# Input loads ahead of stores in the sequence stages, and the first front ahead of the decay spreading in the axis stages

### What is the reference?

```python
# layer 0, and layer 3 with a projection, norm and silu behind it: a scan over all tokens, state 128 x 16
def step(hc, inp):
    dA_t, dBx_t, C_t = inp              # exp(dt*A), dt*B*x, C
    hc = hc * dA_t + dBx_t
    return hc, einsum('bds,bs->bd', hc, C_t)
out = (ys + xc * Dp) * silu(z) @ out_proj.T     # plus a residual

# layer 1: once along columns (h), once along rows (w), sequences of 64, 192 channels, 96 states
dA = einsum('bld,dn->bldn', delta, clip(-exp(clip(A_log, -5, 5)), -5, 5))
c = exp(minimum(reverse_cumsum_of_later(dA), 15.0))
x = cumsum(delta * u * B * c, axis=1) / (c + 1e-06)
y = einsum('bldn,bln->bld', x, C) + u * D
# layer 2: a small convolution that filters the image
```

### Which lines change?

In both sequence stages a tile's input load is issued one step earlier in the sync queue, in front of the wait for a finished sum and its store; the loop is one turn shorter and the last turns are written out. In the axis stages the weight loads are shared by the queues of the sync engine and ScalarE; the first input load waits only for its buffer to be cleared; `s_go` is raised before the decay is sliced and spread; and the 16 slices of the spread decay are made inside the first front, 7 by VectorE, 3 by GpSimd and 6 by ScalarE, with TensorE waiting for all three (`s_dec`) in front of the first exponent matmul.

```diff
@@ -348,17 +348,24 @@
                 for p in range(2):
                     load_input(p, p)
                     load_residual(p, p)
-                with sync.Fori(0, TILES // 2 - 1) as m:
+                sync.wait_ge(s_xz, 1)
+                load_input(2, 0)
+                with sync.Fori(0, TILES // 2 - 2) as m:
                     for p in range(2):
                         i = m * 2 + p
-                        sync.wait_ge(s_xz, i + 1)
-                        load_input(i + 2, p)
+                        sync.wait_ge(s_xz, i + 2)
+                        load_input(i + 3, 1 - p)
                         sync.wait_ge(s_done, i + 1)
                         store(i)
                         load_residual(i + 2, p)
-                for i in (TILES - 2, TILES - 1):
+                for i in range(TILES - 4, TILES):
+                    if i + 3 < TILES:
+                        sync.wait_ge(s_xz, i + 2)
+                        load_input(i + 3, 1 - i % 2)
                     sync.wait_ge(s_done, i + 1)
                     store(i)
+                    if i + 2 < TILES:
+                        load_residual(i + 2, i % 2)
                 sync.wait_ge(s_out, 16 * (TILES + 1))
 
             @block.vector
@@ -767,6 +774,7 @@
 
...
+        s_pad, s_clip, s_asel, s_dec = (sem(tag + n) for n in ("input_cleared", "a_clipped", "a_pieces", "decay_made"))
...
@@ -834,19 +842,11 @@
                 def ld(dst, src):
                     sp.dma_start(dst, src).then_inc(s_w, 16)
                 ld(ident[:], ident_in)
-                ld(inT, w["inT"])
-                ld(upT, w["upT"])
-                ld(dtT, w["dtT"])
-                ld(taps, w["taps"].rearrange("k (j d) -> k j d", j=JB).partition_broadcast(128))
                 for i in range(8):
                     ld(am[16 * i:16 * i + 16].rearrange("p (m n) -> p m n", n=NX),
                        w["alog"].rearrange("(m d) n -> d m n", d=16))
                 for g in range(2):
                     q = slice(64 * g, 64 * g + 64)
-                    ld(down2[:, q], w["down"])
-                    ld(outw2[:, :, g, :], w["outw"].rearrange("e (j d) -> e j d", j=JB))
-                    ld(xpr2[:, :, g, :], w["xpr"].rearrange("r (j d) -> r j d", j=JB))
-                    ld(xpT[q], w["xpT"].rearrange("(j d) n -> d j n", j=JB))
                     ld(cols[q], w["cols"].rearrange("(j d) n -> d j n", j=JB))
                     ld(bn[q], w["bn"])
                     ld(brow[:, :, q], w["rows"].rearrange("r (j d) -> j r d", j=JB))
@@ -868,8 +868,9 @@
                             dst = xt3[q, half * NSEQ:(half + 1) * NSEQ, HIST:HIST + SEQ]
                         sp.dma_start(dst, src).then_inc(s_xt, 16)
 
+                sp.wait_ge(s_pad, 1)
+                load_x(place(0), 0)
                 sp.wait_ge(s_go, 1)
-                load_x(place(0), 0)
                 with sp.Fori(0, NT2 // 8) as m:
                     for k in range(8):
                         F = m * 8 + k
@@ -898,7 +899,8 @@
                     k[0] += 1
                     ins.then_inc(s_prep, 1)
                     dve.wait_ge(s_prep, k[0])
-                for big in (inw, inz, wdt, wbc, wo, xt):
+                v.memset(xt[:], 0.0).then_inc(s_pad, 1)
+                for big in (inw, inz, wdt, wbc, wo):
                     v.memset(big[:], 0.0)
                 v.memset(mask[:], 1.0)
                 v.memset(consts[:, 0:1], C_BIAS)
@@ -906,6 +908,7 @@
...
                 dve.wait_ge(s_w, 16 * NW)
+                v.tensor_scalar(am, am, -5.0, 5.0, ALU.max, ALU.min).then_inc(s_clip, 1)
...
@@ -941,23 +944,25 @@
...
-                v.tensor_scalar(am, am, -5.0, 5.0, ALU.max, ALU.min).then_inc(s_aexp, 1)
-                dve.wait_ge(s_aexp, 3)
...
-                for d in range(16):
-                    last = v.tensor_scalar(decay[:, :, :, d], asel.rearrange("p (m n) -> p m n", n=NX), low4[:, d:d + 1],
-                                           None, ALU.mult)
-                step(last)
                 for m, (s, n) in enumerate([(s_r, 2), (s_wd, 2), (s_add, UN), (s_res, 1), (s_e, 2 * GRP), (s_go, 1)]):
                     v.memset(mark[:, m:m + 1], 0.0).then_inc(s, n)
+
+                def a_pieces():
+                    dve.wait_ge(s_aexp, 2)
+                    step(v.tensor_scalar(am, am, 5.0, None, ALU.min))
...
+                    v.scalar_tensor_tensor(asel, around, pick[:, 2:3], asel, ALU.mult, ALU.add).then_inc(s_asel, 1)
+                    dve.wait_ge(s_asel, 1)
+
+                def make_decay(d):
+                    return v.tensor_scalar(decay[:, :, :, d], asel.rearrange("p (m n) -> p m n", n=NX),
+                                           low4[:, d:d + 1], None, ALU.mult)
 
...
@@ -1021,8 +1026,14 @@
                             rbuf[:, ch % 2, (n + m) % 16, :], ALU.mult, ALU.mult)
                     ins.then_inc(s_wd, 1)
 
+                a_pieces()
                 make_xc(0, 0)
+                for d in range(3):
+                    make_decay(d)
                 prefix(0)
+                for d in range(3, 7):
+                    last = make_decay(d)
+                last.then_inc(s_dec, 1)
                 make_gate(0, 0)
                 product(0, 0, 0, 3)
                 product(0, 0, 1, 3)
@@ -1052,12 +1063,25 @@
             @block.scalar
             def _(act):
                 a = nc.scalar
+
+                def ld(dst, src):
+                    act.dma_start(dst, src).then_inc(s_w, 16)
+                ld(inT, w["inT"])
+                ld(upT, w["upT"])
+                ld(dtT, w["dtT"])
+                ld(taps, w["taps"].rearrange("k (j d) -> k j d", j=JB).partition_broadcast(128))
+                for g in range(2):
+                    q = slice(64 * g, 64 * g + 64)
+                    ld(down2[:, q], w["down"])
+                    ld(outw2[:, :, g, :], w["outw"].rearrange("e (j d) -> e j d", j=JB))
+                    ld(xpr2[:, :, g, :], w["xpr"].rearrange("r (j d) -> r j d", j=JB))
+                    ld(xpT[q], w["xpT"].rearrange("(j d) n -> d j n", j=JB))
                 act.wait_ge(s_prep, 1)
                 act.wait_ge(s_w, 16 * NW)
                 a.activation(bsc[:, 3:4], bn[:, 3:4], ACT.Ln, bias=consts[:, 2:3]).then_inc(s_ac, 1)
                 act.wait_ge(s_ac, 1)
                 a.activation(bsc[:, 3:4], bsc[:, 3:4], ACT.Exp, scale=-0.5).then_inc(s_aexp, 1)
-                act.wait_ge(s_aexp, 2)
+                act.wait_ge(s_clip, 1)
                 a.activation(am, am, ACT.Exp).then_inc(s_aexp, 1)
                 act.wait_ge(s_go, 1)
 
@@ -1142,9 +1166,14 @@
                 parts(1)
                 log(0)
                 bc_copy(2, 0)
+                act.wait_ge(s_asel, 1)
                 piece1(0)
                 piece2(0)
                 sig_z(3)
+                for d in range(10, 16):
+                    last = a.activation(decay[:, :, :, d], asel.rearrange("p (m n) -> p m n", n=NX), ACT.Identity,
+                                        scale=low4[:, d:d + 1])
+                last.then_inc(s_dec, 1)
                 for j in range(2):
                     c_group(0, 0, j, False)
                 for j in range(2):
@@ -1260,6 +1289,10 @@
                 suffix(0)
                 remainder(0)
                 piece3(0)
+                for d in range(7, 10):
+                    last = nc.gpsimd.tensor_scalar(decay[:, :, :, d], asel.rearrange("p (m n) -> p m n", n=NX),
+                                                   low4[:, d:d + 1], None, ALU.mult)
+                last.then_inc(s_dec, 1)
                 for T, par, half, first, last in bodies(pool):
                     F, q = T + 1, 1 - par
                     for U in range(48):
@@ -1413,6 +1446,7 @@
                     gate_proj(0, 3, j)
                 turn_dx(0, None)
                 pe.wait_ge(s_lt[0], 128)
+                pe.wait_ge(s_dec, 3)
                 for ch, j in ((0, 0), (0, 1), (0, 2), (1, 0), (1, 1)):
                     for b in range(2):
                         fill(0, 0, ch, j, b)
```

More of the change, by code:

```diff
@@ L942, in _ @@
                 step(v.tensor_tensor(bsc[:, 1:2], bn[:, 1:2], bsc[:, 2:3], ALU.subtract))
-                v.tensor_scalar(am, am, -5.0, 5.0, ALU.max, ALU.min).then_inc(s_aexp, 1)
-                dve.wait_ge(s_aexp, 3)
[L946 to L954, removed]
-                for d in range(16):
-                    last = v.tensor_scalar(decay[:, :, :, d], asel.rearrange("p (m n) -> p m n", n=NX), low4[:, d:d + 1],
-                                           None, ALU.mult)
-                step(last)
                 for m, (s, n) in enumerate([(s_r, 2), (s_wd, 2), (s_add, UN), (s_res, 1), (s_e, 2 * GRP), (s_go, 1)]):
                     v.memset(mark[:, m:m + 1], 0.0).then_inc(s, n)
+                def a_pieces():
+                    dve.wait_ge(s_aexp, 2)
+                    step(v.tensor_scalar(am, am, 5.0, None, ALU.min))
+                    step(v.tensor_copy(around, am))
```

(8 more changed lines are left out.)

### Where does the old version spend its time?

The page is one execution under the profiler, slowest core; times in us unless marked ns, Lnnn a source line. Parts: engine busy times, 40 slices in busy tenths (PEclk is TensorE's granted clock), DMA queues, the critical chain, the costliest instruction groups (busy, mean ns, idle before and its releaser), DMA issues. The chain is left out here.

```text
span 19112.1 us, 290534 instructions
## 1 busy us (share of the span) xinstructions
PE 16120.1 (84%) x60280; PEld 8249.4 (43%) x60280; DVE 17478.0 (91%) x48304; ACT 13984.3 (73%) x18454; POOL 15672.6 (82%) x10820
## 2 busy tenths in 40 slices
PE   5786888888888888888688888888888888887666
PEld 2333444444444444444344444444444444442222
DVE  3888999999999999999899999999999999996666
ACT  4665777777777777777577777777777777772566
POOL 2665888888888889888699999999999999984555
PEclk8998999999999999999899999999999999998888
DMA  1001000000000000000000000000000000000000
GB/s 33 14 13 14 11 11 10 10 10 11 11 11 11 11 11 11 11 11 11 12 11 11 11 11 11 11 11 11 11 11 11 11 11 11 11 9 22 11 11 10
DMA packets 778298, 228.57 MB, mean 12 GB/s; under 512 B 747760, under 2 KB 750476, under 8 KB 776332
## 3 DMA queue, kind: packets, MB, share of 16 engines
q1 hardware_dynamic: 776332, 206.79, 8.3%
HBM read 143.66 MB, written 62.97 MB: 11 GB/s over the span
## 5 line engine op out<-in xcount | busy, mean ns | idle before, releaser
L1238 POOL TENSOR_TENSOR h_sm<-h_sm,h_wr 128x768 f32<-128x768 f32 x2944 | 5399.7, 1834 | 695.6 <-DVE h_wr L1018 610.2
L1238 POOL TENSOR_TENSOR w_sm<-w_sm,w_wr 128x768 f32<-128x768 f32 x2944 | 5398.5, 1834 | 502.5 <-DVE w_wr L1018 405.0
L1402 PE MATMUL w_pz<-w_xr,w_tri 128*128 128x384 f32 x9984 | 4461.3, 530 | 787.3 <-DVE w_wr L1018 620.9
L1402 PE MATMUL h_pz<-h_xr,h_tri 128*128 128x384 f32 x9984 | 4436.6, 527 | 767.6 <-DVE h_wr L1018 603.5
L1018 DVE SCALAR_TENSOR_TENSOR h_wr<-h_pz,h_bct,h_rbuf 128x192 f32<-128x192 f32 x11776 | 4253.3, 408 | 181.3 <-PE h_pz L1402 180.8
L1018 DVE SCALAR_TENSOR_TENSOR w_wr<-w_pz,w_bct,w_rbuf 128x192 f32<-128x192 f32 x11776 | 4242.2, 408 | 99.2 <-PE w_pz L1402 98.7
L992 DVE SCALAR_TENSOR_TENSOR h_xr<-h_cbuf,h_bct,h_pdx 128x192 f32<-128x192 f32 x9984 | 3635.8, 405 | 73.5 <-issue 32.9
L992 DVE SCALAR_TENSOR_TENSOR w_xr<-w_cbuf,w_bct,w_pdx 128x192 f32<-128x192 f32 x9984 | 3634.5, 405 | 74.1 <-issue 33.1
L1114 ACT ACTIVATE h_cbuf<-h_pe_e,h_consts 128x1024 f32<-128x1024 f32 x2304 | 2525.7, 1112 | 1541.6 <-PE h_pe_e L1390 1341.2
L1114 ACT ACTIVATE w_cbuf<-w_pe_e,w_consts 128x1024 f32<-128x1024 f32 x2304 | 2526.4, 1112 | 1493.9 <-PE w_pe_e L1390 1295.8
L1137 ACT ACTIVATE w_rbuf<-w_pe_e,w_consts 128x1024 f32<-128x1024 f32 x2304 | 2476.3, 1113 | 0.0
(11 more groups left out here) (362 smaller groups left out, 20130.6 us busy)
## 6 DMA issues: line engine op xcount, KB each, us to landing
h_lt<-pieces_s SPq DMA_DIRECT2D x512, 96.0 KB, 4.4
w_lt<-pieces_s SPq DMA_DIRECT2D x512, 96.0 KB, 4.3
pieces_s<-h_pieces SPq DMA_DIRECT2D x384, 48.0 KB, 2.1
pieces_s<-w_pieces SPq DMA_DIRECT2D x384, 48.0 KB, 2.1
h_xt<-first_s SPq DMA_DIRECT2D x34, 128.0 KB, 5.5
w_xt<-first_s SPq DMA_DIRECT2D x34, 128.0 KB, 3.1
m_u<-hn_s SPq DMA_DIRECT2D x32, 128.8 KB, 2.7
m_u<-slots_s SPq DMA_DIRECT2D x32, 128.8 KB, 2.6
```

The lines of the kernel that those rows point to most:

```text
L1238: tt(sm[:, g], sm[:, g], wr[:, u % 3], ALU.add).then_inc(s_add, 1)
L1402: t.matmul(pz[:, P % 2, 0:2 * DX], tri[:], x, start=True, stop=True).then_inc(s_z, 1)
```

### What were the times without the change?

| | us |
|---|---|
| median of 3 runs | 19100.8 (19094.44 to 19101.3) |
| profiled execution, own time | 19113.85 |
| its span | 19112.1 |
| VectorE busy | 17478.0 (91%) |
| TensorE busy | 16120.1 (84%) |
| GpSimd busy | 15672.6 (82%) |
| ScalarE busy | 13984.3 (73%) |
| mean granted TensorE clock | 0.964 of full speed |

### What was predicted before the run?

The prediction took TensorE's input waits in the last stage and the axis heads' preparation as the time to win back: 218 + 110 = 328 us, 19101 to 18773 us, range 18705 to 18850.

### Did it help?

Run time went down by 1.7%.

| | before | after |
|---|---|---|
| median of 4 runs, us | 19101.05 (19094.44 to 19104.05) | 18771.29 (18758.14 to 18776.8) |
| ratio | | 0.9826 (95% interval 0.9814 to 0.9838) |
| span of the profiled execution, us | 19112.1 | 18775.0 |
| mean granted TensorE clock | 0.964 | 0.971 |

What follows compares the result with a forecast made beforehand.

Steps and rivals of the forecast that it cites:

- The main cause of the gain: Last sequence stage: TensorE waits 29 times, 194.0 us in all, for an input load queued behind a tile-end sum's store.
- The term of the last stage: Last sequence stage: the load issued a tile ahead takes back 7.5 us times 29 = 218 us.
- That discount: Last stage: 7.5 us a tile, below VectorE's 8.48 us gap, since GpSimd's tile-end work may become the next wait.
- The term of the axis heads: Heads of both axis stages: the front runs beside the decay's spreading, shared by three engines; 55 us each, 110 us together.
- the expected 55: Head of each axis stage: estimated gain of 55 us, with about 5 us of preparation still coming before the front.
- The rival: Axis stage loops: the other start shifts engines against each other, a third more weighted-product wait, about 420 us; slower 0.02.
- nothing would change in the first sequence stage: First sequence stage: no row shows it waiting for its input, so no change is expected there.

### Why was the prediction right, and where its two terms were off?

The measured time, 18771.29 us, lies 2 us from the predicted 18773, but that nearness is partly luck: of the two terms of the forecast gain one was 40.5 us too small and the other 34.1 us too large, and the errors cancelled. The main cause of the gain was named rightly: in the last sequence stage TensorE waited 29 times, 6.7 us each, for an input whose load stood in the sync queue behind the wait for a sum that GpSimd makes at the end of a tile. With the load a tile ahead, these waits are gone and the stage fell by 258.5 us, from 1586.3 to 1327.8. The shorter heads of the two axis stages gave 75.9 us. With the edit of the sequence stages alone the kernel gained 254.0 us, with that of the axis stages alone 70.5. The forecast had split the same total as 218 and 110.

**The bound.** That the load was held by the sum, not by the transfers in front of it, is shown: with the load ahead of the store and the residual load but behind the sum's wait, the 29 waits stayed at 5.3 us each and the stage gained only 40.5 us.

**The term of the last stage was too small, 218 us for 258.5.** The forecast took 7.5 us a tile, less than one gap of VectorE (8.48 us), on the thought that GpSimd's work at the tile's end would become the next wait. That discount is the step that failed: after the change, between the last stage's first sum and its last, no wait of TensorE or VectorE names GpSimd. VectorE's 29 gaps, 241.3 us in all, are gone, so the discount made up 23 of the 40 us that were missing. The other 17 us lie beyond the gaps. There the forecast left out the clock, though no run separates how much of the 17 us is the clock's. Behind each wait of nearly 7 us TensorE ran at its lower level: a pair of matmuls took 2.08 us there and 1.02 us four microseconds later. With the wait left in place and overwritten matmuls run in it, the stretch from the first sum to the last fell from 1461.9 to 1405.3 us, 1.95 us a wait. The change took that stretch to 1203.5; so of its 258.4 us some 57 are the clock's, if the change wins back the same clock, and by subtraction 202, or 7.0 a wait, are the waiting, near the 6.7 us of TensorE's own rows. Part of the clock's share already lay inside VectorE's gaps (241.3 us with the wait, 218.1 with the added matmuls), which is why the gaps alone come so near. The Trainium skill, "TensorE: Matmul & The Clock Gate", section "HAM oscillation — how this bites in real kernels", describes a kernel whose matrix engine starts again at the lower clock behind every wait for a DMA; the trace agrees, with 0.55 of the full clock granted behind the wait.

**The term of the axis heads was too large, 110 us for 75.9.** The step that failed is that the spreading of the decay, shared by three engines, would fit beside the front at little cost. (The front is the first round of projections, whose pieces go through device memory and back before the first exponent matmul; the head is the whole stretch from the clearing of the accumulator to that matmul.) In the column head the trace gives: 4.0 us from weights loaded by two queues, 50.3 us from the decay leaving the path to the front's start, 5.1 us from the earlier input, which together is the expected 55 and a little more. Then 4.9 us are lost between the front's first VectorE step and the storing of the pieces, as VectorE's slices slow GpSimd's steps (3.22 us for one that took 0.82), 14.3 us because ScalarE's six slices end that long after the pieces would have landed, and 0.3 us elsewhere: 59.4 - 19.5 = 39.9 us, within rounding of the measured 40.1. ScalarE needs 4.9 us a slice (29.43 / 6) and GpSimd 7.2 (21.65 / 3), where VectorE had needed 2.5 (39.51 / 16); the forecast had a row for a slice on VectorE alone and put no price on one of ScalarE or GpSimd, and ScalarE, with six of them, ended last. Both losses were shown by taking them away: with VectorE's slices held back GpSimd's steps returned to 0.82 and 0.91 us (the column head fell by only 2.3 us, since ScalarE's six slices still ended it, the row head by 5.1), and with the decay written in contiguous runs by VectorE alone, held back in the same way, the heads fell from 91 and 86 to 71 and 65 us, 60 and 56 us below the kernel before, which is the size that had been forecast.

**The rival did not happen.** The forecast's way to a slower time was that the earlier start shifts the engines against each other in the loops of the axis stages, at 420 us. Their bodies moved from 7748.7 to 7746.9 and from 7633.7 to 7635.4 us, and TensorE's wait for the weighted products, in the row stage, from 636.2 to 642.4. That nothing would change in the first sequence stage held as well: from its first input load to its last sum it took 1242.9 us before and 1241.2 after.

### What carries over to other kernels?

Price a wait of the matrix engine as the wait plus the slower stretch behind it, and read that stretch's clock in the rows: here 2 of 9 us a wait were clock. Before sharing work between engines, read or measure what each takes for that very form of instruction; an engine that is idle but half as fast at it can end last, as ScalarE did here with 4.9 us a slice against VectorE's 2.5. And where writing is strided, first try another order that writes in a row: here it took the work that was to be hidden from 39.5 to 21 us.

### What did the hardware show that was not expected?

One slice, 1152 values written as one bf16 in every 16, took 2.5 us on VectorE, 4.9 on ScalarE and 7.2 on GpSimd by start to start, while 1536 values in a row took 1.75 us on VectorE, 1.14 ns a value in place of 2.1. In the kernel before VectorE cast 1152 values in a row from f32 to bf16 in 0.76 us, so the bf16 is not what costs, and ScalarE wrote 1152 f32 values in a row in 1.16 us. And VectorE and GpSimd lost more than they gained by making slices at the same time: four and three of them took 29 us together, which VectorE alone makes as seven in about 17 (7 x 2.5).
